# GpSimd's add of each window moved ahead of its table step, in the first stage of a transformer layer

### What does this kernel compute?

```python
# token stage (S4D kernel): h[c, t, l] = Re( sum_n W'[c,t,n] * exp(dt_t * Lambda_n * l) )
dt_Lambda = dt * Lambda                      # 128 x 64, complex
num = jnp.exp(dt_Lambda_neg) - 1
den = jnp.exp(dt_Lambda_neg * L) - 1
Wc  = Wc * num * _reciprocal(den * Lam, EPS)
P   = dt_Lambda[..., None] * pos - P_max[..., None]
h   = jnp.einsum('chn,hnl->chl', Wc, jnp.exp(P)).real        # 64 x 128 x 1024
h = h + attention(layernorm(h), Wq, Wk, Wv, Wo)              # 32 heads, 8 kv heads, causal, rope
h = h + ffn(layernorm(h), A, B, Wr, br)                      # 8 maps of rank 16, softmax router
```

### Which lines change?

In GpSimd's program for the first stage, the add of window `w` is now issued ahead of the table step of the same window instead of behind it. The wait of the table step for the low halves of earlier weight pieces (`w_lo`) is gone. The operations themselves and the waits for the tables stay.

```diff
                 pool.wait_ge(pre_v, N_PRE)
                 for w in range(WINDOWS):
+                    add(w)
                     k, at = (w - 1) // PER_CHUNK, (w - 1) % PER_CHUNK
                     if w >= 1 and k + 1 < CHUNKS:
-                        lows = sum(piece[0] < w - 1 for piece in PIECES)
-                        if at in (0, 2, 3) and lows:
-                            pool.wait_ge(w_lo, lows)
                         if at == 0:
                             pool.wait_ge(tab_v, TV * k + 10)
                             first_angles(nc.gpsimd, k + 1).then_inc(tab_p, 1)
@@
                             pool.wait_ge(tab_v, TV * (k + 1) + 7)
                             pool.wait_ge(tab_p, TP * (k + 1) + 2)
                             digits_m1(nc.gpsimd, k + 1).then_inc(tab_p, 1)
-                    add(w)
```

### What did one profiled run look like?

One profiled execution on the slowest core, in us unless ns is written; L12 is line 12 of the kernel. 1 busy time (PEld: TensorE's weight loads), 2 busy tenths in 40 slices (PEclk: granted clock), 3 DMA queues, 4 the chain that ended last, 5 costly groups with the idle time before them and its releaser, 6 DMA issues.

```text
span 2464.3 us, 58944 instructions
## 1 busy us (share of the span) xinstructions
PE 2328.5 (94%) x18704; PEld 1228.2 (50%) x18704; DVE 1945.1 (79%) x7924; ACT 1847.7 (75%) x6398; POOL 1651.9 (67%) x1529
## 2 busy tenths in 40 slices
PE   3998589999999999999999999999999999999986
PEld 2777244444555444455544445554544545454443
DVE  8999368887877788787778888777888887888864
ACT  5988277777777777777777777777777777777773
POOL 1444177777777777777777777777777777777772
PEclk9999799999999999999999999999999999999997
DMA  2888379999999999999999999999999999999984
GB/s 71 265 255 243 100 146 168 187 183 187 186 183 176 184 185 184 187 187 184 175 181 187 185 185 187 184 176 181 186 184 186 187 183 177 181 186 184 185 164 99
DMA packets 1199526, 443.65 MB, mean 180 GB/s; under 512 B 1149552, under 2 KB 1151856, under 8 KB 1199216
## 3 DMA queue, kind: packets, MB, share of 16 engines
q1 hardware_dynamic: 1199216, 439.89, 90.0%
HBM read 87.42 MB, written 67.11 MB: 63 GB/s over the span
## 4 chain that ended last, share of the span: by engine, by line
PE 69%; DVE 14%; issue 2%; ACT 2%; POOL 1%; DMA 1%; SPq 0%; POOLq 0%; DVEq 0%; ACTq 0%
PE pb L852 8%; PE pb L854 7%; PE pb L853 7%; PE pa L852 6%; PE pa L853 6%; PE pa L854 6%; PE pc L852 4%; PE pv_ps L881 4%; PE pc L854 4%; PE pc L853 4%; PE s_ps L866 4%; DVE pr L1146 2%; DVE bn L1165 2%; DVE h L1256 2%; DVE nrm L1179 2%
## 5 line engine op out<-in xcount | busy, mean ns | idle before, releaser
L1003 ACT ACTIVATE pr<-pr,smin 128x128 f32<-128x128 f32 x2048 | 792.9, 389 | 113.8 <-DVE smin L1146 113.5
L1360 POOL TENSOR_TENSOR p<-pr,p 128x512 f16<-128x512 f32 x512 | 600.6, 1173 | 252.5 <-ACT p L1013 242.3
L1352 POOL TENSOR_TENSOR pr<-pr,rinv 128x512 f32<-128x512 f32 x512 | 529.4, 1039 | 270.3 <-DVE rinv L1154 270.3
L1013 ACT ACTIVATE p<-pr 128x512 f16<-128x512 f32 x512 | 319.6, 624 | 235.2 <-POOL pr L1352 218.7
L1146 DVE CUSTOM_DVE_ANT_0 pr<-s_ps,cst 128x128 f32<-128x128 f32 x2048 | 471.7, 285 | 26.1 <-POOL p L1360 14.1
L1003 ACT ACTIVATION_READ_ACCUMULATOR pr<-pr,smin 128x1 f32 x2048 | 383.8, 187 | 0.0
L611 PE MATMUL hps<-z,xw 128*128 128x256 f32 x848 | 194.0, 389 | 61.9 <-POOL xw L321 42.2
L866 PEld LDWEIGHTS s_ps<-kt,qt 128*128 128x128 f16 x2048 | 152.7, 98 | 144.4 <-DVE smin L1146 44.5
L852 PE MATMUL pa<-wkv_hi,xt 128*128 128x512 f16 x512 | 196.9, 385 | 26.8 <-DMA xt<-xs 26.8
L1200 DVE TENSOR_TENSOR xs<-h_ln,xs 128x512 f16<-128x512 f32 x128 | 123.5, 966 | 124.9 <-ACT xs L1048 124.9
L866 PE MATMUL s_ps<-kt,qt 128*128 128x128 f16 x2048 | 199.9, 221 | 16.1 <-DVE smin L1146 9.6
(11 more groups left out here) (192 smaller groups left out, 5647.0 us busy)
## 6 DMA issues: line engine op xcount, KB each, us to landing
h<-hout SPq DMA_DIRECT2D x128, 256.0 KB, 3.9
h_ln<-h SPq DMA_DIRECT2D x64, 512.0 KB, 4.2
h_res<-h SPq DMA_DIRECT2D x64, 512.0 KB, 4.7
out<-h SPq DMA_DIRECT2D x64, 512.0 KB, 5.4
pt<-p SPq DMA_TRANSPOSE x512, 3.4
xa<-x SPq DMA_DIRECT2D x16, 256.0 KB, 4.0
xb<-x SPq DMA_DIRECT2D x32, 128.0 KB, 3.7
wst<-wq SPq DMA_DIRECT2D x8, 512.0 KB, 5.9
```

The source lines that it names most:

```text
L1003: last = A.activation(p, p, ACT.Exp, bias=smin[g % 2][:, j:j + 1], scale=-1.0, accum_out=rsum[g % 2][:, j:j + 1])
L1013: A.activation(p16[g % 2][:, 0:HG * P], pr[g % 2][:, :], ACT.Copy).then_inc(ph_done, 1)
L1352: nc.gpsimd.tensor_tensor(p3, p3, rinv[g % 2][:, :].unsqueeze(2).broadcast_to([P, HG, P]), ALU.mult).then_inc(p_norm, 1)
L1360: nc.gpsimd.tensor_tensor(p[:, HG * P:], pr[g % 2][:, :], p[:, 0:HG * P], ALU.subtract).then_inc(pl_done, 1)
```

### How long did it take before?

| what | value |
|---|---|
| median of 3 runs | 2466.1 us (2465.85 to 2467.17) |
| profiled execution, its own time | 2466.1 us |
| its span | 2464.3 us |
| busy: TensorE, VectorE, ScalarE, GpSimd | 94%, 79%, 75%, 67% |
| one chunk of the first stage, 151.0 to 177.6 us | TensorE 24.86, VectorE 24.80, ScalarE 23.72, GpSimd 12.84 us busy |
| granted TensorE clock in that chunk | 1.00 |

### What happened to the run time?

The kernel now needs 0.54% more time.

The changed kernel takes 2479.5 us (median of 5, 2478.7 to 2480.6) against 2466.1 us before: ratio 1.0054, 95% interval 1.0043 to 1.0065. It is 13.4 us slower. The profiled execution took 2480.2 us, with a span of 2478.4 us.

What follows compares the result with a forecast made beforehand. VectorE makes every z just before TensorE wants it, so its delays count beyond its idle time. 2 x 1.0 + 4 x 0.1 + 0.2 = 2.6 us of loss gave 2469.0 us, range 2465.5 to 2478.5.

Steps and rivals of the forecast that it cites:

- The add comes no earlier: GpSimd's adds: already prompt, so none comes forward; each table step only moves back by an add of about 2.4 us.
- Angles: VectorE's turns wait for the moved angle step: 1.3 us net; slack leaves 0.1 in four late chunks, 1.0 in two others.
- Digits: Digit step moved behind its add on GpSimd: should cost 0.1 us, swallowed with the angle cost by about 1.5 of slack.
- Table product: Table product moved behind its add on GpSimd: no cost of its own in the sum, only a part in the risk.
- The risk case: VectorE's copy-like TENSOR_SCALAR at an add's end: table product goes first, 1.25 us lost in seven chunks, about 2477; three in ten.
- The first chunk: First chunk of the first stage: ample slack for VectorE's delay.
- The sum: First stage: 2 x 1.0 + 4 x 0.1 + 0.2 = 2.6 us, carried whole into the second stage: 2469.0 us.

### Why was the prediction wrong?

The prediction was 2469.0 us, within 2465.5 to 2478.5, with a change of at most 0.2% as the likeliest; the kernel took 2479.5, 13.4 more than before. Three steps of GpSimd were moved behind an add: the angle step (`first_angles`), the table product (`table_i`) and the digit step (`digits_m1`). They run once in each chunk of four windows, seven times in all. Between the first and the last chunk there are two early ones, in which VectorE waited about 0.45 us for ScalarE before the change, and four late ones, in which it waited about 1.5.

**The add comes no earlier: held.** The add already started about 0.15 us after VectorE's partial product, with the table step ahead of it. In the changed kernel the table step simply follows. The moved operations are delayed for nothing.

**Angles: held, and absorbed.** The prediction had VectorE idle for the angles and starting them 1.5 us late, 1.3 net in every chunk, largely absorbed by a later wait for ScalarE's high half of `wo`. The trace shows 1.28 us of idle, 1.09 net of the 0.19 that the first operation no longer loses. With the angle step alone moved, the two early chunks became 0.9 and 0.6 us longer (1.0 was predicted for each) and the late ones absorbed it, leaving VectorE 1.7 us late. The kernel took 2465.8 us against 2466.3 for the kernel before, timed beside it, which is not told apart. That even the 1.7 us hardly show comes from the last chunk, and was not foreseen: TensorE's clock stayed at 1.00 over 231 to 240 us, where the kernel before was granted 0.81, and a wait there fell from 1.57 to 0.59 us. In the kernel with all three moved that wait is 1.53.

**Digits: the step that failed.** The prediction priced the digit step at 0.1 us a chunk, as if only the arrival of its result counted, and let the slack of the chunk cover that 0.1 too. VectorE's product `turns<-ss,tab`, which reads two tiles from SBUF, does not run beside GpSimd's digit step; it grew from 0.68 to 1.53 us, 0.85 a chunk. And it stands behind the last wait that could absorb anything and ahead of the first `z` that TensorE is waiting for. The digit step alone behind its add gave 2472.7 us, 6.5 above the kernel before. An added GpSimd operation of the same size that no engine waits for, with every step at its old place, stretched the product to the same 1.53 us and the late chunks to 27.5 us as well, and gave 2472.8 us: the overlap costs it, not the lateness.

**Table product: priced at nothing, and its risk put at the wrong operation.** The prediction feared that a copy-like TENSOR_SCALAR on VectorE, caught by the end of the add, would be overtaken by the table product and lose 1.25 us. That operation had met the end of an add before the change too (0.62 us from 165.73, the add ending at 166.06); only the table product right behind the add was new. It was not overtaken: it kept 0.61 us, going in between GpSimd's two operations, and GpSimd's product was the one that waited (1.46 instead of 1.28). Then VectorE's next product, `tab<-expo,turns`, stood behind that one and took 1.64 instead of 0.69. With the table product alone moved, that 0.95 us fits into the wait for the high half of `wo` in a late chunk: 2467.8 us, not told apart from 2466.3. The risk case of about 2477 us lies near what was measured, but by luck: the hold it named did not happen, and the 0.95 and 0.85 us came from two others.

**The first chunk: put at nothing.** It was said to have ample slack. It does not absorb everything: in the changed kernel its low half of `wo` began 0.89 us later, and the held digits product made it 1.75.

**The sum: one slack, spent once.** The prediction's own terms give 2466.1 + 2.6 = 2468.7 us, not 2469.0, which changes nothing here. Moved alone, the three steps cost -0.4, +1.5 and +6.5 us, 7.5 together (exactly -0.44, +1.48, +6.46); moved all, 13.4. These totals include what the last chunk gave back; the low half of `wo` of the last late chunk lies ahead of it, and there VectorE was late by 1.70, 0.86 and 4.93 us, 7.5 together, and by 13.8 with all moved. Each of the first two used the same slack of about 1.5 us in a late chunk and 0.45 in an early one. The angle step and the table product moved together cost 4.7 us, not 1.0 (5.15 us late at that low half, not 2.56). The chunk lengths say the same. A late chunk had 26.64 us with 1.52 of waiting, so 25.12 of work; with 1.28 - 0.19 + 0.95 + 0.85 = 2.89 more it comes to 28.01, and the one from 191.83 to 219.75 us took 27.92. An early one had 26.64 with 0.48 of waiting: 26.16 + 2.89 = 29.05, and the one from 105.36 us took 29.04. In both VectorE has no wait left but the one for the angles.

**The clock of TensorE: a smaller part, not foreseen.** Busy time and granted clock of TensorE after the change (columns: window, its length, busy with number of matmuls, granted clock, DMA share, GB/s):

```profile
132.10:136.00 3.90, 3.90 (x12) 0.67 0.98 297
...
217.40:222.00 4.60, 4.56 (x14) 0.65 0.96 301
```

and in the kernel before, at the place that answers to the first:

```profile
125.40:131.00 5.60, 5.53 (x26) 1.00 0.95 307
```

Twice ahead of the last chunk, in which it falls in the kernel before as well, the clock fell for part of a stretch from its upper level (2.4 GHz, 1.00 in these rows) toward the lower (1.2 GHz), right behind idle time of TensorE that had grown from 0.89 to 1.96 us in the first case and from 1.10 to 1.95 in the second. The 56 matmuls that follow took 14.01 us instead of 12.49, ScalarE was late by that, and VectorE then waited 0.82 + 0.27 and 0.69 + 0.28 us for the high halves. With 0.82 + 0.27 = 1.09 us of waiting on top of the 28.01, the chunk from 134.40 us comes to 29.10; it took 29.18. The Trainium skill says in TensorE: Matmul & The Clock Gate, section Part 1: The HAM clock gate, that a gate lowers the clock to half by how busy TensorE has been; the trace agrees in that each drop stands behind idle time (granted 0.67 and 0.65). Four other gaps of 1.95 to 1.96 us in the same stage were followed by no drop. About 2 us of the 13.4 go this way; it was read from the traces and not isolated by a run.

**The dropped waits are no part of the loss.** With the order of before and only the waits for the low halves dropped, the kernel took 2465.7 us against 2465.8. That kernel did lose 0.5 us in each early chunk, as the digit step ran into VectorE's `wo_lo` (1.79 and 1.72 us instead of 1.23), and got it back in the last chunk. In the changed kernel the digit step comes later, behind the add, and `wo_lo` keeps 1.21 to 1.23 us.

The main cause, then, is this: the table steps were moved onto the moments at which VectorE runs products of two SBUF tiles, and such a product does not get done while a GpSimd operation runs; 0.95 + 0.85 us a chunk of held products and a 1.28 us wait for the angles exceed the 1.5 us or less of slack that VectorE had. The Trainium skill states the rule in SBUF — State Buffer, section Summary: rules for kernel authors: where a VectorE instruction with two SBUF inputs meets a GpSimd instruction that reads SBUF, the second one to issue "fully blocks" until the first finishes. The trace agrees in both directions: VectorE's product ended 0.54 us after GpSimd's digit step, and when VectorE's `wkv_lo` had begun 0.17 us earlier, GpSimd's angle step took 1.42 us instead of 1.05. By that rule the digit step would have been priced as a hold, not as a late result.

Open: the second stage began 15.3 us later, the span ended 14.1 us later. Where the second stage gave back 1.2 us was not looked into; repeated times of the kernel before differ by several us (2462.1 to 2470.1). Whether TensorE's clock holds or falls in the last chunk in the other executions of a kernel is not known either, as each kernel has one trace.

### What carries over to other kernels?

Before moving an operation of GpSimd, list what VectorE runs at the new place: an operation with two SBUF inputs or a copy-like one does not run beside it, and the loss shows as a longer operation, not as a wait. Look for the same operation's duration at different places of the trace; an end at a fixed distance behind the end of a GpSimd operation gives the hold away. Count each wait that can absorb a delay once for the whole path, in the order in which the delays come, and treat a delay behind the last such wait as paid in full.

### What did the runs show of the hardware?

- A held VectorE operation does most of its work after GpSimd's ends: products of 512 columns, which take 0.68 us when nothing holds them, ended 0.54 us after it, one having started 1.10 and one 0.99 us ahead of that end; the copy-like one of 512 columns 0.29 us after it. `wo_lo`, of 1024 columns, ended 1.08 us after a digit step. The sum `z<-z` shows it too: 0.76 us where it met the last 0.2 us of an add, and 1.10 where it met more of it.
- Of two GpSimd operations back to back, a waiting VectorE operation goes in between: the TENSOR_SCALAR that met the end of the add kept 0.61 us, and the GpSimd operation behind took 1.46 instead of 1.28. At the digit step the sum `z<-z` went in, and that step took 1.50 instead of 1.05. Then the two engines alternate.
- VectorE's products with one input in PSUM (`pi<-xb,top_i`, `z<-u,tab`) kept their mean of 1.21 us from 150 to 230 us, where GpSimd's operations ran beside many of them.
